# The root of the output norm moved inside the block inverse on POOL

**Trace summary.** How to read it: one execution, slowest core, us unless ns; L and a number is a source line. 1 busy time by engine, 2 the same in 40 slices (tenths; PEclk the granted TensorE clock), 3 DMA queues, 4 the chain that set the end, 5 groups by cost and what they waited for, 6 DMA issues and landing times.

```text
span 2482.2 us, 79972 instructions
## 1 busy us (share of the span) xinstructions
PE 2381.9 (96%) x23918; PEld 1949.9 (79%) x23918; DVE 2065.0 (83%) x5470; ACT 1831.5 (74%) x6234; POOL 1698.9 (68%) x4565
## 2 busy tenths in 40 slices
PE   4799999999999999999999999999999999999996
PEld 3678787887878888788887888888888888888885
DVE  3788888888888888888888888888888888888888
ACT  1577777777777777777777777777777777777772
POOL 0677677776767767677677776767767777677774
PEclk9899999999999999999999999999999999999998
DMA  3212222212222221221222122121212222221121
GB/s 132 45 38 56 42 52 45 49 40 45 52 45 49 48 50 40 45 49 46 52 44 54 36 47 51 44 54 40 57 37 44 54 41 56 41 52 41 40 57 36
DMA packets 406620, 120.91 MB, mean 49 GB/s; under 512 B 307064, under 2 KB 384712, under 8 KB 406344
## 3 DMA queue, kind: packets, MB, share of 16 engines
q1 hardware_dynamic: 401992, 103.76, 19.1%
q10 hardware_dynamic: 4608, 16.91, 2.3%
HBM read 71.35 MB, written 44.90 MB: 47 GB/s over the span
## 4 chain that ended last, share of the span: by engine, by line
PE 74%; POOL 8%; ACT 6%; DMA 4%; issue 3%; DVE 3%; POOLq 1%; SPq 0%; ACTq 0%; DVEq 0%
PE bank L338 16%; PE bank L332 13%; PE bank L424 9%; PE bank L344 7%; PE bank L497 7%; PE bank L467 4%; POOL prod L953 3%; PE bank L357 3%; POOL tl L957 3%; PE bank L401 3%; PE bank L416 3%; PE bank L489 3%; PE bank L389 3%; DMA m_rows<-mp 2%; ACT ys L572 2%
## 5 line engine op out<-in xcount | busy, mean ns | idle before, releaser
L957 POOL TENSOR_TENSOR tl<-tl,prod 32x14 f32<-32x14 f32 (+6 forms) x1820 | 554.6, 305 | 142.6
L953 POOL TENSOR_TENSOR prod<-lanes,tl 32x14 f32<-32x14 f32 (+6 forms) x1820 | 474.9, 261 | 142.5
L338 PE MATMUL bank<-xw,wh 128*128 (+1 forms) x2096 | 529.8, 394 | 21.2 <-ACT os L650 15.4
L338 PEld LDWEIGHTS bank<-xw,wh 128*128 128x128 f32 x2096 | 380.3, 190 | 104.4 <-issue 37.4
L753 DVE SCALAR_TENSOR_TENSOR cv<-bank,wh,cv 128x256 f32<-128x256 f32 x786 | 343.7, 480 | 136.1 <-ACT cv L567 134.9
L753 DVE SCALAR_TENSOR_TENSOR ckq<-bank,wh,ckq 128x256 f32<-128x256 f32 x786 | 367.6, 481 | 24.6 <-ACT ckq L567 11.7
L943 POOL TENSOR_TENSOR tl<-lanes,cst 32x256 f32<-32x256 f32 x130 | 109.0, 839 | 302.4 <-DMA lanes<-m_rows 302.4
L650 ACT ACTIVATE os<-os,rstd 128x128 f32<-128x128 f32 x512 | 163.6, 390 | 175.6 <-POOL rstd L966 175.6
L424 PE MATMUL bank<-xw,wh 128*128 (+1 forms) x1048 | 262.4, 392 | 16.4 <-DVE ckq L753 7.1
L344 PE MATMUL bank<-state,kq 128*128 128x256 f32 x1024 | 263.5, 380 | 0.0
L497 PE MATMUL bank<-wo,og 128*128 128x256 f32 x1032 | 245.7, 381 | 0.9 <-DVE og L837 0.9
(11 more groups left out here) (135 smaller groups left out, 5607.7 us busy)
## 6 DMA issues: line engine op xcount, KB each, us to landing
gr<-g_rows SPq DMA_DIRECT2D x132, 256.0 KB, 3.3
m_rows<-mp SPq DMA_DIRECT2D x130, 256.0 KB, 2.3
mp<-cst SPq DMA_DIRECT2D x1040, 4.0 KB, 1.8
tu<-from_lanes SPq DMA_DIRECT2D x1032, 8.0 KB, 1.7
wh<-wall ACTq DMA_DIRECT2D x16, 776.0 KB, 4.4
from_lanes<-tl SPq DMA_DIRECT2D x258, 32.0 KB
lanes<-m_rows SPq DMA_DIRECT2D x130, 32.0 KB, 1.9
wo<-wout ACTq DMA_DIRECT2D x16, 256.0 KB, 3.0
```

The costliest lines, as they stand in the source:

```text
L338: last = nc.tensor.matmul(bank(g, NB, WIN), w[:, n, k, :], xw[:, cx, k, :, :], start=k == 0, stop=k == KT - 1)
L953: nc.gpsimd.tensor_tensor(part, bc(lanes[:, j, j + 1:], 2, j), bc(tl[:, 0, j, 0:j], 1, n), ALU.mult).then_inc(g_step, 1)
L957: nc.gpsimd.tensor_tensor(tl[:, 0, j + 1:, 0:j], tl[:, 0, j + 1:, 0:j], part, ALU.subtract).then_inc(g_step, 1)
```

**Old kernel.**

| what | value |
|---|---|
| time, median of 3 | 2483.76 us |
| the profiled execution: time, span | 2484.12 us, 2482.2 us |
| TensorE busy | 2381.9 us, 96% |
| VectorE busy | 2065.0 us, 83% |
| ScalarE busy | 1831.5 us, 74% |
| POOL busy | 1698.9 us, 68% |
| ScalarE idle until rstd | 175.6 us, 128 times |
| POOL idle until the lanes arrive | 302.4 us, 130 times |
| mean granted TensorE clock | 0.992 |

**Reference program.**

```python
core = _delta_rule(query, key_, value, g, beta)
var = jnp.mean(core * core, axis=-1, keepdims=True)
core_n = core * lax.rsqrt(var + EPS) * norm_w
core_n = core_n * jax.nn.silu(z.astype(jnp.float32))
...
return jnp.einsum('bsv,hv->bsh', core_n, Wout)
```

**Change tried.** In the steady turns, POOL waits for var and makes rstd ahead of column 13 of the block inverse (columns 1 to 14 are made), and no longer after the inverse and its transposed copy. Number, shape and operands of the instructions stay as they are.

```diff
                     for j in range(1, BLK - 1):
                         n = BLK - 1 - j
+                        if steady and j == BLK - 3:
+                            pool.wait_ge(d_var, m3 + 1)
+                            nc.gpsimd.tensor_tensor(rstd[:], var[:], mhalf[:], ALU.pow).then_inc(g_rstd, 1)
                         part = prod[:, 0:n * j].rearrange("p (i c) -> p i c", i=n)
...
                     own()
                     nc.gpsimd.tensor_tensor(tl[:, 1], tl[:, 0].rearrange("p a b -> p b a"), all1, ALU.mult).then_inc(g_blk, 1)
-
-
-                if steady:
-                    pool.wait_ge(d_var, m3 + 1)
-                    nc.gpsimd.tensor_tensor(rstd[:], var[:], mhalf[:], ALU.pow).then_inc(g_rstd, 1)
```

**Estimate beforehand.** The prediction took TensorE, busy for 96% of the span, to bound the kernel. It summed 2483.8 - 15.4 (wait for the scaled output) + 3 (tiles read back) to about 2471 us, range 2466 to 2481 us.

**After the run.** The edit saved 1.0% of the run time.

The changed kernel took 2457.94 us (median of 4 runs, 2457.08 to 2458.53), the kernel before 2483.35 us (4 runs, 2482.91 to 2484.47): a ratio of 0.9897, 95% interval 0.988 to 0.9914, some 25 us less. The profiled executions have spans of 2482.2 us before and 2456.5 us after. In both, the granted TensorE clock is 1.00 from 200 to 2400 us, so the clock has no part in the difference.

A forecast was written before the change was run, and what follows sets the result against it.

The forecast's parts named there:

- The late turn: Item after new weights load, once per head: var should be ready, root about 2 us earlier, TensorE's 0.9 us wait goes.
- TensorE did not wait there, so that is worth nothing: Ordinary items: the root runs one microsecond earlier, with no TensorE wait to remove; items should keep their length.
- the late wait: TensorE's wait for the scaled output, about once per head: 17 times, 15.4 us in all, expected to go.
- 3 us given back for the tiles of the block read back: Late item: block 1 us later, its store some 0.6 us later, lengthening TensorE's waits for the tiles; estimated 3 us lost.
- The strongest way to slower: Block 2 us later in all 128 items delays tiles read back: 0.1 us per item gives about 2485 us, 0.2 us 2497.

**Why the prediction was right in its direction and too small.**

**The main cause of the measured gain** is one wait of TensorE for the scaled output, ahead of the second projection of a turn (a turn is one step of the kernel's pipeline, some 18 us, eight to a head). The root came too late for it in 76 of the 127 turns measured: by little in 59 ordinary ones, by 1 us and more in one turn of each head. The records show 23.4 us lost there before the change and none after. With the root left where it was and this wait alone taken away, the kernel took 2459.33 us, against 2457.94 us with the root moved and 2485.19 us before in the same session; with both, 2457.72 us. So the two are the same gain, and nothing else that the change does to POOL or to the block is needed to explain it.

**The late turn was right.** The prediction said that TensorE loses its time once per head, where POOL ends the inverse late, that var is ready there, and that a root some 2 us earlier takes the wait away. It was so but for var, for which POOL still stood 0.17 to 0.47 us in these turns; the root came 1.9 to 2.4 us earlier all the same. Sixteen turns of 19.12 to 19.58 us, one in each head, went, and after the change all turns but the first are 18.05 or 18.06 us. The load that makes them late is that of the head's output weights: with it cut to a few columns the late turns were gone and the kernel took 2469.79 us.

**The step that failed first: "TensorE did not wait there, so that is worth nothing", of the ordinary turns.** It did wait, for 3.9 us in all. What a late signal holds back is not the matmul but its weight load, which would start ahead of it. The timeline of the kernel before, in an ordinary turn:

```profile
1213.13 1.28 ACT L650 ACTIVATE os<-os,rstd 128x128 f32<-128x128 f32 x4 [1.33 <-POOL rstd L966]
...
1213.46 0.85 PEld L338 LDWEIGHTS bank<-xw,wh 128*128 128x128 f32 x4
...
1213.67 2.00 PE L338 MATMUL bank<-xw,wh 128*128 x8
...
1214.52 0.74 PEld L338 LDWEIGHTS bank<-xw,wh 128*128 128x128 f32 x4 [0.21 <-issue]
```

The four weight loads of the first projection end at 1214.31, the scaling ends at 1214.41, and the next weight load starts at 1214.52. In the records of a like turn, the weight load starts 0.18 us later than in the changed kernel (6.69 against 6.51 us into the turn), and the matmuls behind the first one 0.066 us later: 0.11 us of the delay does not reach them. (By its record the matmul before is still running then, until 6.89 us into the turn; that this is the reason was not tested.) Idle times under 0.15 us are not listed as waits, and the matmuls show none; the hint was the weight loads' idle 0.21 us, put down to "issue". It stood in the list of waits (the first line is of the kernel before, the second of the changed one):

```profile
PEld bank L338 <- issue: 37.4, 77, 3.1
...
PEld bank L338 <- issue: 3.1, 1, 3.1
```

Of the 77, 76 are this very weight load, 34.2 us in all: in the 17 turns with a listed wait of the matmuls and in the 59 ordinary ones. In the ordinary turns the projection came 0.05 to 0.07 us late each time, 3.9 us in all, about a sixth of the gain, and after the change in none.

The Trainium skill, "TensorE: Matmul & The Clock Gate", section "Step-by-step: what each phase is for", says that weight loads are pulled ahead of matmuls in flight while the matmuls stay in order. The trace agrees: in the changed kernel a weight load of this stretch starts while the matmul ahead of it is running, 0.22 us before its own matmul.

**The second: the late wait was mis-sized, 15.4 us where it cost 19.5.** The prediction took the listed idle time of the matmuls, 0.9 us each, as the time lost. A late turn in the timeline of the kernel before:

```profile
1305.10 1.28 ACT L650 ACTIVATE os<-os,rstd 128x128 f32<-128x128 f32 x4 [2.78 <-POOL rstd L966]
...
1306.49 0.74 PEld L338 LDWEIGHTS bank<-xw,wh 128*128 128x128 f32 x4 [1.67 <-issue]
...
1306.52 1.12 PE L338 MATMUL bank<-xw,wh 128*128 x4 [1.28 <-ACT os L650]
```

The listed idle time is 1.28 us, but everything behind it is 1.52 us later than in the same turn of the changed kernel. In a full stretch a matmul of this projection starts each 0.22 us while its record lasts 0.38 us; the idle time is counted from the end of the last record, and so leaves out the 0.16 us by which records overlap. The first matmul behind the pause then has a record of 0.46 us, which is the other 0.08. With 0.24 us more at each of the 17 waits (one in each head and one in the very first turn), 15.4 us become 19.5, and 19.5 us is also how much later the projection's last matmul starts in these turns.

The Trainium skill, "Perfetto Trace Analysis", section "Tensor Engine Instruction (MATMUL, LD_WEIGHTS)", says that the end of a matmul's record is estimated and not observed. The overlap of 0.16 us fits that; that the estimate is the reason was not tested.

**The third: 3 us given back for the tiles of the block read back, where next to nothing was.** POOL's block goes to DRAM by a store and comes back in eight tiles. The block comes 2 us later on POOL (0.6 to 1.1 us in the late turns), about as predicted, but its store hardly moved, since SyncE issues it only after another store, that of the rows, as the prediction had said of the ordinary turns: from the third head on it starts 6.32 to 6.44 us into the turn, before 6.26 to 6.42 us. The last of the eight tiles then lands 14.0 to 14.7 us into the turn, and the weight load that needs them starts at 15.0 us. The listed wait for these tiles fell from 5.0 us to 1.9 us. The strongest way to slower, the tiles coming too late in all turns, did not come for that reason: some 0.3 us and more were free. Only in the first head did these tiles lengthen a turn, before the change by 0.8 us and after it by 0.9 us.

In sum: 15.4 us were counted and 3 us taken off, 12.4 us; the span fell by 25.7 us. Of the 13.3 us between, 4.1 are the mis-sized late wait, 3.9 the ordinary turns and 3.0 the 3 us taken off. Some 0.8 us are the rest of the turns: 1.8 us that stood elsewhere in the turns before, 0.9 of them in turns right behind late ones, less 1.0 us after the change. The last 1.5 us lie ahead of the first turn and behind the last and are open.

**What to carry to other kernels.**

Read the deadline of a signal to TensorE at the weight load and not at the matmul, and compare the spacing of like stretches in different turns: turns of 18.11 us beside turns of 18.05 us were in the trace before the change, with no listed wait of a matmul to tell of it, only the weight loads' idle time put down to "issue". Price a stall by how much later the next work starts than in a turn without it, not by the idle time listed; and where an operation waits behind a long chain on its engine, put it at the point where its input becomes ready, if the rest of the chain has a later deadline. Look too at who waits for the result and whether that wait has to stand there: moving the wait was worth as much as moving the work.

**What the runs showed of the hardware.**

From the end of the last scaling on ScalarE to the start of the weight load that waits for it, 0.11 us passed, in ordinary turns as in late ones (6.579 to 6.693 and 8.035 to 8.149 us into the turn); in the last turn of each unrolled group of four it was 0.05 us. The matmuls were late by what the weight load was late less 0.11 us, in both kinds of turn.

Two transfers of 256 KB met once per head: with the output weights' load issued 0.3 us ahead of the rows' store, the store landed 3.4 to 3.6 us after its issue instead of 2.3; with it issued 0.5 us ahead, as in the changed kernel, 3.0 to 3.3 us from the second head on. With the output weights' load cut to a few columns the store landed after 2.3 us in every head but the first. A part of the late turns' delay went that way, and POOL's wait for var took in the rest: in the turn behind such a meeting it was 0.17 to 0.47 us, instead of 1.1 us.
